# A streamed product with row sums: 29 load tiles of four, two and one chunks in place of 35 of four and one

**Trace summary.** How to read it: one execution, slowest core, us unless ns; L and a number is a source line. 1 busy time by engine, 2 the same in 40 slices (tenths; PEclk the granted TensorE clock), 3 DMA queues, 4 the chain that set the end, 5 groups by cost and what they waited for, 6 DMA issues and landing times.

```text
span 141.2 us, 1024 instructions
## 1 busy us (share of the span) xinstructions
PE 96.0 (68%) x416; PEld 28.2 (20%) x416; DVE 107.7 (76%) x59; ACT 1.9 (1%) x2; POOL 2.3 (2%) x7
## 2 busy tenths in 40 slices
PE   0029957856856955955955965865875779999750
PEld 0003311311311311311221221221221133332110
DVE  0000789889878988988987987987988979999762
ACT  3000000000000000000000000000000000000010
POOL 2000000000000000000000000000000000000021
PEclk9999999999999999999999999999999999999997
DMA  5999999999999999999999999999999999999102
GB/s 148 409 439 429 439 424 429 439 419 439 419 439 419 429 434 429 429 419 439 419 434 429 434 429 409 444 424 434 424 429 434 391 410 411 404 413 391 48 0 74
DMA packets 5333, 54.91 MB, mean 389 GB/s; under 512 B 593, under 2 KB 849, under 8 KB 2641
## 3 DMA queue, kind: packets, MB, share of 16 engines
q1 hardware_dynamic: 5184, 54.72, 92.1%
q10 hardware_dynamic: 144, 0.13, 0.3%
HBM read 54.59 MB, written 0.26 MB: 388 GB/s over the span
## 4 chain that ended last, share of the span: by engine, by line
issue 96%; POOLq 1%; POOL 0%; DVE 0%; DVEq 0%
POOLq L32 1%; DVE result L186 0%; POOL result L198 0%; DVEq L32 0%; POOL ones L197 0%; DVEq L185 0%; POOLq L215 0%; POOLq L200 0%
## 5 line engine op out<-in xcount | busy, mean ns | idle before, releaser
L118 PE MATMUL acc<-ring 128*64 128x512 f32 x392 | 91.0, 608 | 39.3 <-DMA ring<-in_packed_dram 39.3
L155 DVE TENSOR_TENSOR body_sum<-body_sum,ring 128x2048 f32<-128x2048 f32 x38 | 85.4, 2288 | 13.3 <-DMA ring<-in_packed_dram 13.3
L118 PEld LDWEIGHTS acc<-ring 128*64 128x64 f32 x392 | 26.6, 139 | 102.5 <-DMA ring<-in_packed_dram 59.4
L155 DVE TENSOR_TENSOR body_sum<-ring 128x2048 f32<-128x2048 f32 x2 | 4.5, 2288 | 15.1 <-DMA ring<-in_packed_dram 15.1
L164 DVE TENSOR_TENSOR tail_sum<-tail_sum,ring 128x1024 f32<-128x1024 f32 x11 | 13.5, 1225 | 0.4
L200 POOL TENSOR_SCALAR positive<-sums 128x512 uint32<-128x512 f32 x1 | 1.5, 1491 | 135.3 <-ACT sums L191 135.3
L124 PE MATMUL sum_ps<-body_sum,ones 128*64 128x512 f32 x16 | 3.6, 592 | 0.0
L191 ACT COPY sums<-sum_ps 128x512 f32<-128x512 f32 x1 | 0.6, 585 | 134.0 <-DVE turned L169 134.0
L169 DVE STREAM_TRANSPOSE turned<-sum_ps 128x512 f32<-128x512 f32 x1 | 0.7, 717 | 2.0 <-PE sum_ps L124 2.0
L124 PEld LDWEIGHTS sum_ps<-body_sum,ones 128*64 128x64 f32 x16 | 1.1, 137 | 2.3 <-issue 2.3
L124 PE MATMUL sum_ps<-tail_sum,ones 128*64 128x512 f32 x4 | 1.1, 618 | 0.7 <-DVE tail_sum L164 0.7
(11 more groups left out here) (4 smaller groups left out, 0.4 us busy)
## 6 DMA issues: line engine op xcount, KB each, us to landing
ring<-in_packed_dram SPq DMA_DIRECT2D x21, 2176.0 KB, 42.2
ring<-in_packed_dram SPq DMA_DIRECT2D x14, 544.0 KB, 13.5
out_dram<-result SPq DMA_DIRECT2D x1, 128.0 KB, 1.8
out_dram<-result ACTq DMA_DIRECT2D x1, 128.0 KB, 1.8
```

Source lines behind the costliest of these rows:

```text
L118: mm = nc.tensor.matmul(acc[DIM * h:DIM * (h + 1), :], slot(n)[:, c, BATCH:WIDTH], slot(n)[:, c, HALF * h:HALF * (h + 1)], start=first, st ...
L155: nc.vector.tensor_tensor(body_sum[:, g, :], before, slot(n)[:, g, 0:BATCH], ALU.add).then_inc(body_added, 1)
```

**Starting point.**

| | before |
|---|---|
| device time, median of 3 | 143.05 us |
| profiled execution: its time, its span | 143.04 us, 141.2 us |
| DMA, mean over the span | 389 GB/s |
| VectorE busy | 107.7 us (76%) |
| TensorE busy (matmul) | 96.0 us (68%) |
| granted TensorE clock | 0.995 |
| GB/s in the 40 slices of the span | 419 to 444 in most of the body, 391 to 413 in the singles |

**Reference program.**

```python
out = jnp.matmul(inputs, embeddings)
s = jnp.sum(inputs, axis=-1, keepdims=True)
out = jnp.where(s > 0, out / s, jnp.zeros_like(out))
```

**Patch.** The loads become 22 tiles of four chunks, three of two and four singles, 98 chunks as before. The last single has 96 rows, which makes 12512 packed rows in place of 12544. VectorE adds tile 21 into `body_sum`, and the chunks of the pairs one at a time into `tail_sum`. The flush comes after the second pair.

```diff
-BODY = 21
-SINGLES = 14
+BODY = 22
+SIZES = [CHUNK_TILE] * BODY + [2] * 3 + [1] * 4
 SLOTS = 9
-ROWS_PADDED = P * (BODY * CHUNK_TILE + SINGLES)
+LAST_ROWS = 96
+ROWS_PADDED = P * (sum(SIZES) - 1) + LAST_ROWS
...
-    FLUSH_AFTER = BODY + 4
+    FLUSH_AFTER = BODY + 1
...
         def tail_count(n):
-            return n - BODY
+            return sum(SIZES[BODY:n + 1]) - 1
...
-                if n < BODY:
-                    rows = packed[n * C * P:(n + 1) * C * P, :]
-                    sp.dma_start(slot(n)[:], rows.rearrange("(p c) w -> p c w", c=C)
-                                 ).then_inc(landed[n % SLOTS], 16)
-                else:
-                    at = BODY_ROWS + (n - BODY) * P
-                    sp.dma_start(slot(n)[:, 0, :], packed[at:at + P, :]).then_inc(landed[n % SLOTS], 16)
+                at, k, size = P * sum(SIZES[:n]), rows_of(n), SIZES[n]
+                rows = packed[at:at + k * size, :]
+                sp.dma_start(slot(n)[0:k, 0:size, :], rows.rearrange("(p c) w -> p c w", c=size)
+                             ).then_inc(landed[n % SLOTS], 16)
...
             for n in range(LAST):
                 wait_landed(pe, n)
-                for c in range(chunks(n)):
+                for c in range(SIZES[n]):
                     mm = multiply(n, c, n == 0 and c == 0, False)
...
-            sum_rows(slot(LAST)[:, 0, 0:BATCH], False, True).then_inc(sums_ready, 1)
+            sum_rows(slot(LAST)[0:LAST_ROWS, 0, 0:BATCH], False, True).then_inc(sums_ready, 1)
...
+            for n in range(BODY, LAST):
                 wait_landed(dve, n)
-                before = slot(BODY)[:, 0, 0:BATCH] if n == BODY + 1 else tail_sum[:]
-                nc.vector.tensor_tensor(tail_sum[:], before, slot(n)[:, 0, 0:BATCH],
-                                        ALU.add).then_inc(tail_added, 1)
+                for c in range(SIZES[n]):
+                    if n == BODY and c == 0:
+                        continue
+                    done = tail_count(n) - SIZES[n] + c
+                    if done:
+                        dve.wait_ge(tail_added, done)
+                    before = tail_sum[:] if done else slot(BODY)[:, 0, 0:BATCH]
+                    nc.vector.tensor_tensor(tail_sum[:], before, slot(n)[:, c, 0:BATCH],
+                                            ALU.add).then_inc(tail_added, 1)
```

More of the change, by code:

```diff
@@ L23, in rec_kernel @@
     C = CHUNK_TILE
-    TILES = BODY + SINGLES
+    TILES = len(SIZES)
     LAST = TILES - 1
-    BODY_ROWS = BODY * C * P
-    FLUSH_AFTER = BODY + 4
+    FLUSH_AFTER = BODY + 1
     QUAD = 32
@@ L77, in wait_landed @@
             eng.wait_ge(landed[n % SLOTS], 16 * (n // SLOTS + 1))
-        def chunks(n):
-            return C if n < BODY else 1
         def body_count(n):
@@ L87, in tail_count, with rows_of @@
         def tail_count(n):
-            return n - BODY
+            return sum(SIZES[BODY:n + 1]) - 1
+        def rows_of(n):
+            return LAST_ROWS if n == LAST else P
         def wait_slot_free(eng, n):
@@ L94, in wait_slot_free @@
                 eng.wait_ge(body_added, body_count(max(old, 1)))
-            elif tail_count(max(old, BODY + 1)):
-                eng.wait_ge(tail_added, tail_count(max(old, BODY + 1)))
+            else:
+                eng.wait_ge(tail_added, tail_count(old))
         @block.sync
@@ L116, in multiply @@
             def multiply(n, c, first, last):
+                k = rows_of(n)
                 for h in range(2):
-                    mm = nc.tensor.matmul(acc[DIM * h:DIM * (h + 1), :], slot(n)[:, c, BATCH:WIDTH],
-                                          slot(n)[:, c, HALF * h:HALF * (h + 1)], start=first, stop=last)
+                    mm = nc.tensor.matmul(acc[DIM * h:DIM * (h + 1), :], slot(n)[0:k, c, BATCH:WIDTH],
+                                          slot(n)[0:k, c, HALF * h:HALF * (h + 1)], start=first, stop=last)
                 return mm
             def sum_rows(x, first, last):
+                k = x.shape[0]
                 for h in range(2):
-                    mm = nc.tensor.matmul(sum_ps[DIM * h:DIM * (h + 1), :], ones[:],
+                    mm = nc.tensor.matmul(sum_ps[DIM * h:DIM * (h + 1), :], ones[0:k],
                                           x[:, HALF * h:HALF * (h + 1)], start=first, stop=last)
@@ L156, in _ @@
                                             ALU.add).then_inc(body_added, 1)
[L157 to L161, removed]
-                wait_landed(dve, n)
-                before = slot(BODY)[:, 0, 0:BATCH] if n == BODY + 1 else tail_sum[:]
-                nc.vector.tensor_tensor(tail_sum[:], before, slot(n)[:, 0, 0:BATCH],
-                                        ALU.add).then_inc(tail_added, 1)
+            for n in range(BODY, LAST):
+                wait_landed(dve, n)
+                for c in range(SIZES[n]):
[7 more added lines that the diff above has]
+                                            ALU.add).then_inc(tail_added, 1)
             dve.wait_ge(sums_ready, 1)
```

**Predicted.** DMA paces the body, then TensorE bounds the tail: the reduction starts 0.45 us later, at 133.7 us, less 0.05 to 0.1 won back. That sums to about +0.35 us, 143.4 us, between 142.95 and 143.75.

**After the run.** The edit hardly moved the run time (+0.32%).

| | before | after |
|---|---|---|
| device time, median of 9 runs each | 143.14 us (142.93 to 143.38) | 143.55 us (143.46 to 143.69) |
| profiled execution: its time, its span | 143.04 us, 141.2 us | 143.56 us, 141.8 us |
| start of the reduction of `tail_sum` | 133.26 us | 133.81 us |
| busy VectorE, busy TensorE | 107.7 us, 96.0 us | 107.3 us, 96.8 us |

The ratio after/before is 1.0032, with a 95% interval of 1.0024 to 1.0041. The quotient of the two medians, 1.0029, lies inside it. The change made the kernel slower, by about 0.3%.

A forecast was written before the change was run, and what follows sets the result against it.

The forecast's parts named there:

- DMA paces the body: Body: loads set the pace, so tile 21 arrives about 5.2 us after tile 20, at 118.9 us.
- TensorE becomes late, by 0.45 us: Tail: TensorE is the later engine, busy to 133.7 us; the `tail_sum` reduction starts there instead of at 133.26.
- 0.05 to 0.1 us won back: Reduction of `tail_sum`: its work runs on without a drain and may win back 0.05 to 0.1 us.
- the sum: Whole kernel: the terms together give about +0.35 us, 143.4 us.
- the place of the flush: Tail, TensorE: the flush (3.44 us) stands behind the second pair, landing about 124.2 us; it used to start at 121.5.
- VectorE's end: Tail: VectorE ends tile 21 at about 123.35 us; eight adds of 1.256 us bring it to 133.4, 0.2 us later.
- four chunks are cheaper to add in a body tile: Tile 21, VectorE: four chunks are added more cheaply, but the 0.7 us wait in front eats this.
- the shorter last load saves nothing: Last single: 32 rows fewer, about 0.3 us of DMA, save nothing; it lands near 132 us, needed at 134.5.
- the landing of the last loads: Tail: the last pair and three singles have each landed by the time TensorE comes to them, up to 133.7 us.

**Why the prediction was right.**

**The main cause, and what it was worth.** The change is slower by 0.41 us (143.55 for 143.14 us, ratio 1.0032), because the reduction of `tail_sum`, behind which the rest takes as long as before (1.99 us to the transpose for 1.98), starts at 133.81 us where it started at 133.26. Two chains reach it at the same time, and both became longer. The first is TensorE's. With the 22nd body tile it sits idle for 1.54 us until all four chunks of that tile are there, while with pairs in the tile's place it worked on. From then on it has 13 chunks to multiply and four to reduce, 17 x 0.86 = 14.6 us, with no slack, and it is free at about 133.75 us. Before, it had waited 0.72 us for VectorE at this point. The second is VectorE's adds, which ended at 133.20 us and now end at 133.76: some 0.2 us of this comes with the body tile, and 0.35 us with the order of VectorE's waits, which the diff turned round. The kernels with one edit each show that it is both. With VectorE's chain alone shortened, by the order of its waits, the reduction started at 133.70 us and the ratio was 1.0024. With TensorE's alone shortened, by half of the flush left out, it started at 133.82 and the ratio was 1.0035. With both it started at 133.45 and the ratio was 1.0013. The interval of the last (1.0004 to 1.0021) lies below that of the changed kernel (1.0024 to 1.0041).

**Right: DMA paces the body, so tile 21 comes one body step later.** The prediction said 118.9 us; it started at 118.97. The body's step stayed at 5.20 us and all of the difference lies behind it.

**Right: TensorE becomes late, by 0.45 us, and its slack is used up.** The prediction added chunk times and had TensorE free at 133.7 us, the later of the two engines. With VectorE out of the way, by the order of the waits put back, TensorE started the reduction at 133.70 without a wait. With 21 body tiles, five pairs and the same waits, TensorE had 0.45 and 0.52 us of waits again, the reduction started at 133.38 and the ratio fell to 1.0006 (0.9997 to 1.0015), so it is the extra body tile that took the slack. But in the changed kernel TensorE was not the later one: VectorE ended at the same moment, and the weight load of the reduction waited for it.

**Not borne out in the changed kernel: 0.05 to 0.1 us won back.** The prediction took this off its 0.45 us, because TensorE would go into the reduction without a pause. With the waits put back, where it did, the way from the start of the reduction to the transpose was 1.94 us in place of 1.99. In the changed kernel, where the weight load waited for VectorE, nothing was won. Together with a start at 133.81 in place of 133.7 this accounts for the 0.52 us between the two profiled executions, where the sum had 0.35; the medians differ by 0.41.

**Wrong in emphasis: the place of the flush.** The prediction told TensorE's lateness as a flush (its reduction of `body_sum`) that now stands behind the second pair. Moved in front of that pair, with VectorE's waits put back, it started 1.95 us earlier, yet the reduction started only 0.13 us earlier, once the 0.10 us of an earlier body is taken off. TensorE had waited about 0.1 us for the second pair (its work was done near 124.14 us, and it went on at 124.25). The arithmetic held because its terms summed up a stretch without gaps, in which order hardly matters.

**Missed, and hidden by luck: VectorE's end, 133.4 us forecast and 133.76 measured.** The prediction took 1.256 us for each tail add, from the rows of before. Five of the adds stepped by 1.33 us, 0.07 us more each, which makes 0.35 us. These are the adds with two waits, on the load and on the previous add, and the diff had turned their order round: the load first, then the previous add. With the order turned back the seven adds took 8.79 us in place of 9.06, and VectorE ended at 133.36, as the prediction had computed. The number of adds was right; the swap of the two lines stood in the diff, and the prediction gave it no price. It changed the time little, since TensorE came at the same moment anyway: with the order put back the reduction started 0.11 us earlier and the ratio was 1.0024 for 1.0032, with overlapping intervals. That was luck. With TensorE relieved by half of the flush, VectorE alone held the reduction at 133.82 and the ratio at 1.0035, so had TensorE not been late as well, the forecast would have been short by the whole 0.36 us.

The Trainium skill (Perfetto Trace Analysis, Identifying Dependency Chains) says that an instruction that waits on several engines may have extra instructions in front of it that hold the further wait conditions. No row here shows such instructions; what the rows show is the 0.07 us.

**Right: four chunks are cheaper to add in a body tile, and the wait before it eats this.** Two adds of 2048 columns took 4.49 us and four tail adds take 4 x 1.256 = 5.02 us; the 0.70 us idle before tile 21 is more than the difference, by 0.17 us. With the waits in the old order and TensorE relieved, the reduction still started at 133.45, 0.19 us later than before. The prediction had said 0.2.

The Trainium skill (VectorE: DVE Perf Modes, The TRN2 errata — SBUF-src ops pay a fixed extra latency per instruction) gives an fp32 add of two tensors as (N + 151) / 0.96 ns for N columns, an estimate of 1224 ns for 1024 and 2291 ns for 2048. The traces agree, with 1225 and 2288 ns.

**Right: the shorter last load saves nothing.** The loads were over by 133 us, before TensorE came to the last chunk at 134.7. With 128 rows in it the kernel took 143.59 us, ratio 1.0031 (1.0019 to 1.0044), like the changed kernel.

**Off by almost a microsecond, without effect: the landing of the last loads.** The prediction needed all but the last single to be there when TensorE came to them. Its own pace, the second pair at 124.2 us, then 1.33 us a chunk for a pair and 1.36 for a single, puts the single before the last near 130.9 us, an estimate from these numbers. With half of the flush left out, TensorE waited until 131.89 us for it. In the changed kernel it comes there a microsecond later, so this cost nothing, but the margin was smaller than thought.

**What to carry to other kernels.**

When loads set the pace, small tiles near the end let the other engines work on while data still arrive; a large tile makes them idle until it is complete and then hands them all of its work at once. Add up, for each engine, what it must still do from the arrival of the last large tile to the end, and compare it with its slack before the final join. Where two chains meet there, shortening one shows next to nothing until the other is shortened too (here 0.11 us and 0, and 0.36 us with both). In a chain of short dependent operations, look at the order of the waits: here the wait that is met last in time, written first, kept the steps at 1.26 us, and written last made them 1.33.

**What the runs showed that was not expected.**

The order of two waits in front of a dependent VectorE operation was worth 0.07 us an operation. Waiting first for the previous add and then for a load that has already landed gave 1.26 us a step; the other way round gave 1.33. Only the order differed between the two kernels. The other runs agree: the kernel before and all four kernels with its order had steps of 1.26 us, and the three kernels with the turned order took 9.06 us for seven adds in place of 8.78 to 8.79. Why it costs this, no run shows.

The loads ended no earlier with 96 rows in the last one than with 128, but rather later, though they carry less. These are windows of one microsecond of the changed kernel (busy time and instructions of PE, PEld, DVE, ACT and POOL, then granted clock, DMA share, GB/s). They still show traffic behind 132 us:

```profile
129.00:130.00 1.00, 1.00 (x8) 0.40 (x6) 0.90 (x2) 0.00 (x0) 0.00 (x0) 1.00 1.05 226
...
131.00:132.00 1.00, 1.00 (x6) 0.29 (x4) 0.90 (x2) 0.00 (x0) 0.00 (x0) 1.00 0.32 122
132.00:133.00 1.00, 1.00 (x8) 0.40 (x6) 0.90 (x2) 0.00 (x0) 0.00 (x0) 1.00 0.05 22
133.00:134.00 1.00, 1.00 (x8) 0.22 (x6) 0.76 (x1) 0.00 (x0) 0.00 (x0) 1.00 0.00 0
```

The same windows with 128 rows in the last load:

```profile
129.00:130.00 1.00, 1.00 (x8) 0.30 (x6) 0.90 (x2) 0.00 (x0) 0.00 (x0) 1.00 0.94 379
...
131.00:132.00 1.00, 1.00 (x8) 0.29 (x4) 0.90 (x2) 0.00 (x0) 0.00 (x0) 1.00 0.16 65
132.00:133.00 1.00, 1.00 (x8) 0.30 (x6) 0.90 (x2) 0.00 (x0) 0.00 (x0) 1.00 0.00 0
```

With 128 rows there is one trace of the changed kernel. All six kernels with 96 rows look alike: from 129 to 130 us the DMA engines were as busy (share 0.96 to 1.10) but moved only 205 to 235 GB/s in place of 379, and from 132 to 133 us there were still 9 to 22 GB/s. The kernel before, which also has 128 rows in its last load but singles in front of it, moved 413 GB/s from 129 to 130 us and 4 from 132 to 133. The cause is open. It touched nothing here, since the last chunk is needed at 134.7 us.
